# An attention and FFN layer: the FFN split into three stages, |w| sums of w2 and w3 moved beside it, a key and value ring of six spaces

**Trace summary.** One profiled execution on the slowest core, in us unless ns is written; L12 is line 12 of the kernel. 1 busy time (PEld: TensorE's weight loads), 2 busy tenths in 40 slices (PEclk: granted clock), 3 DMA queues, 4 the chain that ended last, 5 costly groups with the idle time before them and its releaser, 6 DMA issues.

```text
span 4309.3 us, 54194 instructions; the slowest of 8 cores (4282.0 to 4309.3 us)
## 1 busy us (share of the span) xinstructions
PE 3972.5 (92%) x17922; PEld 1781.2 (41%) x17922; DVE 2647.2 (61%) x4358; ACT 949.1 (22%) x2410; POOL 167.2 (4%) x228
## 2 busy tenths in 40 slices
PE   7999699979698979787999799999999999999997
PEld 2444244424243434233444344444444444444443
DVE  5416788777878776768866654454454554454546
ACT  3432333222323232534531100000000000000000
POOL 0001000010000001011100000000000000000000
PEclk8889899989899989899999799999999999999999
DMA  7879666888688889896764131231221221321312
GB/s 232 261 207 291 215 204 195 276 260 274 187 259 260 280 277 302 275 307 197 245 232 130 40 117 59 69 96 52 88 88 59 88 83 55 98 73 56 107 59 78
DMA packets 272309, 725.21 MB, mean 168 GB/s; under 512 B 30880, under 2 KB 31136, under 8 KB 262560
## 3 DMA queue, kind: packets, MB, share of 16 engines
q1 hardware_dynamic: 192848, 476.35, 36.1%
q0 software_dynamic: 51712, 197.15, 14.0%
q10 hardware_dynamic: 27472, 48.26, 3.0%
HBM read 644.04 MB, written 77.60 MB: 167 GB/s over the span
## 4 chain that ended last, share of the span: by engine, by line
PE 60%; DVE 15%; DMA 14%; issue 4%; DVEq 4%; ACT 2%; SPq 1%; ACTq 1%; POOL 0%; POOLq 0%
PE bank L692 14%; PE bank L694 14%; PE bank L634 6%; PE bank L635 6%; PE bank L636 6%; DVE pair L829 4%; DMA gam<-w 4%; PE bank L715 3%; PE bank L717 3%; PE pair L717 3%; PE pair L715 3%; DMA kv<-k_h 3%; DMA kv<-v_h 3%; DVE sc L832 3%; DVE ab L860 2%
## 5 line engine op out<-in xcount | busy, mean ns | idle before, releaser
L634 PE MATMUL bank<-ws,xs 128*128 128x512 bf16 x3072 | 1204.4, 392 | 247.5 <-DVE ws L809 207.7
L635 PE MATMUL bank<-ws,xs 128*128 128x512 bf16 x3072 | 1204.4, 392 | 0.0
L636 PE MATMUL bank<-ws,xs 128*128 128x512 bf16 x3072 | 1202.3, 391 | 0.0
L692 PE MATMUL bank<-xs,q 128*128 128x512 bf16 x2816 | 1069.6, 380 | 1.7 <-DVE xs L814 1.7
L694 PE MATMUL bank<-xs,q 128*128 128x512 bf16 x2816 | 1069.4, 380 | 0.0
L634 PEld LDWEIGHTS bank<-ws,xs 128*128 128x128 bf16 x3072 | 307.8, 100 | 669.0 <-issue 363.5
L636 PEld LDWEIGHTS bank<-ws,xs 128*128 128x128 bf16 x3072 | 308.6, 100 | 388.6 <-issue 72.0
L635 PEld LDWEIGHTS bank<-ws,xs 128*128 128x128 bf16 x3072 | 307.5, 100 | 370.0 <-issue 62.5
L860 DVE SCALAR_TENSOR_TENSOR ab<-kv,sc,ab 128x128 f32<-128x128 f32 x1440 | 391.9, 343 | 72.6 <-DMA kv<-v_h 72.3
L692 PEld LDWEIGHTS bank<-xs,q 128*128 128x128 bf16 x2816 | 276.1, 98 | 335.2 <-issue 4.4
L694 PEld LDWEIGHTS bank<-xs,q 128*128 128x128 bf16 x2816 | 276.0, 98 | 333.3 <-issue 2.4
(11 more groups left out here) (77 smaller groups left out, 2242.6 us busy)
## 6 DMA issues: line engine op xcount, KB each, us to landing
gam<-w SPq DMA_DIRECT2D x528, 256.0 KB, 6.8
fw<-w SPq DMA_DIRECT2D x264, 512.0 KB, 4.1
kv<-k_h POOLq DMA_DIRECT2D x56, 1024.0 KB, 12.6
xs<-xs_h SPq DMA_DIRECT2D x56, 1024.0 KB, 15.1
kv<-v_h POOLq DMA_DIRECT2D x56, 1024.0 KB, 8.7
kv<-k_h POOLq DMA_DIRECT2D x40, 768.0 KB, 9.4
kv<-v_h POOLq DMA_DIRECT2D x40, 768.0 KB, 7.9
stg<-xT SPq DMA_DIRECT2D x64, 256.0 KB, 6.2
```

The lines of the kernel that those rows point to most:

```text
L634: e.matmul(bk, xs_ap(tb, 0, j), w_ap(ci, 0), start=(i == 0), stop=False)
L635: e.matmul(bk, xs_ap(tb, 0, j), w_ap(ci, 1), start=False, stop=False)
L636: m = e.matmul(bk, xs_ap(tb, 1, j), w_ap(ci, 0), start=False, stop=(i == n - 1))
L692: e.matmul(bk, qw, ap(xs, hf * 16384 + j * 128, [[4096, 4], [1, 128]]), start=(j == 0), stop=False)
```

**Old kernel.**

| | before |
|---|---|
| measured times, three runs | 4336.63, 4751.77, 4792.43 us |
| profiled execution, its own time | 4310.88 us |
| span of its slowest core | 4309.3 us (cores: 4282.0 to 4309.3 us) |
| TensorE (PE) matmuls busy | 92% |
| VectorE (DVE) busy | 61% |
| ScalarE (ACT) busy | 22% |
| DMA moved | 725.21 MB, mean 168 GB/s |

**Computes.**

```python
def attention(x):                      # 16 heads of 128
    q = rmsnorm(x @ wq.T + bq, gq); k = rmsnorm(x @ wk.T + bk, gk); v = x @ wv.T + bv
    # 16 shifts along the sequence, 5 rolls of the channels of q mixed by w_mix
    scores = einsum('cblhd,bslhd->blhsc', q_all, k[:, idx]) * D ** -0.5
    attn = softmax(einsum('blhsc,c->blhs', scores, w_mix[0]))
    return einsum('blhs,bslhd->blhd', attn, v[:, idx]).reshape(B, L, H * D) @ wo.T + bo

def quantize(w):                       # needs the sum of |w| over the whole matrix first
    gamma = mean(abs(w))
    return clip(round(w / (gamma + 1e-8)), -1, 1)

def ffn(x):                            # w1, w2: 5632 x 2048, w3: 2048 x 5632
    x1 = x @ quantize(w1).T
    x2 = x @ quantize(w2).T
    return (sigmoid(x1) * x2) @ quantize(w3).T

x = layernorm(x + attention(x))
x = layernorm(x + ffn(x))
```

**Modification.**

- The |w| sums of w2 and w3 leave the attention part: only the 176 tiles of w1 remain there, two to a slot. Those of w2 and w3 are taken in the FFN's first two stages, in 176 tiles of twice the size.
- The FFN goes through all of w1 first (sigmoids to DRAM), then all of w2 (sigmoids back, the gated layer to DRAM), then the second product in 8 passes (half of the tokens, 512 output columns), each accumulating over all 44 chunks in PSUM. w3 is fetched and quantized twice, once for each half of the tokens.
- The residual rows go to DRAM and come back during the second product.
- The ring of keys and values has six spaces of two blocks in place of three of four; the bytes are the same.

```diff
+KVN, KVB = 6, 2
-        k = -(-n // 4)
+        k = -(-n // KVB)
...
-GT = 528
+GT = 176
...
-for _v in range(2, NSLOT - 34):
+for _v in range(8, NSLOT - 34):
-    for _i in range(0 if _busy else 4):
+    for _i in range(0 if _busy else 2):
...
+FIRST = [(0, 0), (1, 0), (0, 1), (1, 1)] + [(g, hf) for g in range(2, 2 * NC) for hf in range(2)]
+PASSES = [(hf, ds) for hf in range(2) for ds in range(4)]
+NB = len(PASSES) * (NC // 2)
+FW = ([(w, c, h) for w in (0, 1) for c in range(NC) for h in range(2)]
+      + [(2, m, i) for i in range(len(PASSES)) for m in range(NC // 2)])
+G2T = 176
+G2_W2, G2_W3 = (0, 38), (38, 84)
...
-    kv = sb("kv", 6144, at=o_acc + 16384)
+    kv = sb("kv", KVN * KVB * 512, at=o_acc + 16384)
...
+        def second(i):
+            hf, ds = PASSES[i]
+            for c in range(NC):
+                if c % 2 == 0:
+                    e.wait_ge(dv_fq, FW_N[(2, c // 2, i)] + 1)
+                if ds == 0:
+                    n = NC * hf + c
+                    e.wait_ge(hd_ld[n % 8], 16 * (n // 8 + 1))
+                for t in range(4):
+                    if c == 0 and i >= 2:
+                        e.wait_ge(dv_ad, 4 * (i - 2) + t + 1)
+                    elif c == 0 and i == 1 and t == 0:
+                        e.wait_ge(dv_mu, 2 * NC)
+                    bk = bank[((0, 1, 6, 7), (2, 3, 4, 5))[i % 2][t]]
+                    hd = hid[(NC * hf + c) % HR]
+                    qw = ap(q3[(NC // 2 * i + c // 2) % 4], (c % 2) * 512, [[1, 512]])
+                    e.matmul(bk, ap(hd, t * 256, [[1, 128]]), qw, start=(c == 0), stop=False)
+                    m = e.matmul(bk, ap(hd, t * 256 + 128, [[1, 128]]), qw, start=False, stop=(c == NC - 1))
...
+        for g in range(2, 2 * NC):
+            first(g, 0)
+            first(g, 1)
...
+        for i in range(len(PASSES)):
+            second(i)
...
+        def sigmoid(g, hf):
...
+            e.activation(ap(sg[g % 3], hf * 512, [[1, 512]]), bank[(2, 3, 4, 5)[n % 4]],
+                         ACT.Sigmoid).then_inc(ac_sg, 1)
+            if hf == 1:
+                e.wait_ge(ac_sg, n + 1)
+                e.dma_start(out=dap(sg_h, g * 131072, [[1024, 128], [1, 1024]]),
+                            in_=sg[g % 3][:]).then_inc(sg_st[g % 3], 16)
...
+            for i in G2.get(g, []):
+                e.wait_ge(g2_ld[i % 4], 16 * (i // 4 + 1))
+                gt = ap(gam2, (i % 4) * 1024, [[1, 1024]])
+                e.activation(gt, gt, ACT.Abs, accum_out=gacc2[:, i:i + 1]).then_inc(ac_g2, 1)
...
+        for k in range(NB):
+            if k + 8 < NB:
+                fw_in(NF1 + k + 8)
+            while nh < min(HR, 16 + 3 * k):
+                hd_in(nh)
+                nh += 1
+            if 12 <= k < 20:
+                row_in(k - 12)
```

More of the change, by code:

```diff
@@ L339 @@
 AO_N = {k: i for i, k in enumerate(AO)}
[L342 to L348, removed]
-PROD_AT = {k: p for p, k in PROD.items()}
-FW_N = {f: i for i, f in enumerate(FW)}
-GC = 4
+NC = 44
+FIRST = [(0, 0), (1, 0), (0, 1), (1, 1)] + [(g, hf) for g in range(2, 2 * NC) for hf in range(2)]
+N1 = {k: i for i, k in enumerate(FIRST)}
+PASSES = [(hf, ds) for hf in range(2) for ds in range(4)]
+NB = len(PASSES) * (NC // 2)
+FW = ([(w, c, h) for w in (0, 1) for c in range(NC) for h in range(2)]
+      + [(2, m, i) for i in range(len(PASSES)) for m in range(NC // 2)])
+FW_N = {f: i for i, f in enumerate(FW)}
+NF1 = 4 * NC
+PROD_AT = {k: p for p, k in PROD.items()}
+G2T = 176
+G2_W2, G2_W3 = (0, 38), (38, 84)
+G2 = {}
+for _w, (_a, _b) in enumerate((G2_W2, G2_W3)):
+    for _i in range(88):
+        G2.setdefault(_a + (_b - _a) * _i // 88, []).append(88 * _w + _i)
+G2_RED = {41: 1, 84: 2}
+G2_THR = {42: 1, 86: 2}
+HR = 48
 def ap(t, off, dims, p0=0, np_=128):
@@ L382, in build_nc @@
     p_h = nc.dram_tensor("p_h", [4, 8, 128, 512], F32).ap()
+    r_h = nc.dram_tensor("r_h", [8, 128, 2048], F32).ap()
+    sg_h = nc.dram_tensor("sg_h", [NC, 128, 1024], F32).ap()
+    hd_h = nc.dram_tensor("hd_h", [2, NC, 128, 1024], BF16).ap()
     base = (nc._sbuf_addr_for_side("left") + 63) // 64 * 64
@@ L414, in build_nc @@
     lnrs2 = sb("lnrs2", 16, at=o_gacc + 1024 + 768 + 64)
+    gacc2 = sb("gacc2", G2T)
+    o_xs = o[0]
     xs = sb("xs", 32768, BF16)
+    o_sc = o[0]
+    sc = sb("sc", 2048)
+    gam = sb("gam", 2048)
     o_acc = o[0]
@@ L426, in build_nc @@
     pad = sb("pad", 544)
[L427 to L431, removed]
-    qa = sb("qa", 1024, BF16, at=o_w + 2048 * 14)
[L433 to L436, removed]
+    assert o_sc == o_xs + 65536 and o_stg == o_w + RW * 2048
+    fw0 = sb("fw0", 4096, at=o_sc)
+    fw = sb("fw", 4096, at=o_w + 2048 * 16)
+    q12 = [sb("q12_%d" % i, 2048, BF16, at=o_w + 2048 * s) for i, s in enumerate((10, 12, 0))]
+    q3 = [sb("q3_%d" % i, 1024, BF16, at=o_w + 2048 * s) for i, s in enumerate((8, 9, 0, 1))]
+    qa = sb("qa", 1024, BF16, at=o_w + 2048 * 14)
+    sg = [sb("sg%d" % i, 1024, at=o_w + 2048 * (2 + 2 * i)) for i in range(3)]
+    hst = [sb("hst%d" % i, 2048, BF16, at=o_stg + 4096 + 4096 * i) for i in range(2)]
+    gam2 = sb("gam2", 4096, at=o_acc + 49152)
+    hid = [sb("hid%d" % i, 1024, BF16, at=o_acc + 49152 + 2048 * i if i < 8 else o_xs + 2048 * (i - 8))
+           for i in range(HR)]
+    row = [sb("row%d" % i, 2048, at=at) for i, at in enumerate(
+        [o_acc + 8192 * i for i in range(6)] + [o_w + 2048 * 4, o_w + 2048 * 10])]
     es = ExitStack()
@@ L459, in build_nc @@
     cst_ld = [sem("cst_ld%d" % i) for i in range(5)]
-    kv_ld = [sem("kv_ld%d" % i) for i in range(3)]
+    kv_ld = [sem("kv_ld%d" % i) for i in range(KVN)]
     dv_s = sem("dv_s")
@@ L493, in build_nc @@
     ac_sg = sem("ac_sg")
+    sg_st = [sem("sg_st%d" % i) for i in range(3)]
+    sg_ld = [sem("sg_ld%d" % i) for i in range(3)]
     dv_mu = sem("dv_mu")
@@ L496, in build_nc @@
     dv_sl = sem("dv_sl")
+    hd_st = [sem("hd_st%d" % i) for i in range(2)]
+    hd_ld = [sem("hd_ld%d" % i) for i in range(8)]
+    g2_ld = [sem("g2_ld%d" % i) for i in range(4)]
+    ac_g2 = sem("ac_g2")
+    rh_st = sem("rh_st")
+    rw_ld = [sem("rw_ld%d" % i) for i in range(8)]
     pe_g2 = sem("pe_g2")
+    pe_o = sem("pe_o")
     dv_ad = sem("dv_ad")
@@ L540, in wait_ev, with wait_g2 @@
             e.wait_ge(dv_q, q_count(u - 2))
+    def wait_g2(e, i, c):
+        if c < NC - 1:
+            e.wait_ge(pe_g2, (NC - 1) * i + c + 1)
+        else:
+            e.wait_ge(pe_o, 4 * i + 4)
     def q_count(u):
@@ L696, in first @@
             m.then_inc(pe_g1, 1)
[L698 to L718, removed]
+        def second(i):
[16 more added lines that the diff above has]
+                    m = e.matmul(bk, ap(hd, t * 256 + 128, [[1, 128]]), qw, start=False, stop=(c == NC - 1))
+                    if c == NC - 1:
+                        m.then_inc(pe_o, 1)
+                if c < NC - 1:
                     m.then_inc(pe_g2, 1)
@@ L740, in _ @@
                 tr_x2(tb)
[L741 to L746, removed]
+        first(0, 1)
+        first(1, 1)
+        for g in range(2, 2 * NC):
+            first(g, 0)
+            first(g, 1)
+            if g in G2_RED:
+                w = G2_RED[g]
+                e.wait_ge(dv_g, 2 * w + 1)
+                e.matmul(bank[6][:, 0:1], ones[:], gcol[:, w:w + 1], start=True, stop=True).then_inc(pe_g, 1)
+        for i in range(len(PASSES)):
+            second(i)
     @bl.vector
@@ L898, in soft_b, with finish_stats @@
             e.tensor_tensor(s2, s2, ap(mx, 0, [[1, 32], [0, 16]]), ALU.mult).then_inc(dv_sb, 1)
[L900 to L903, removed]
+        def finish_stats(tb, st_t, mv_t, rs_t, done):
             e.drain(fusable=True)
@@ L909, in stats, with norm @@
             e.reciprocal(rs_t[:, 2 * tb:2 * tb + 1], rs_t[:, 2 * tb:2 * tb + 1]).then_inc(done, 1)
-        def norm(tb, mv_t, rs_t, ready, done):
+        def stats(tb):
+            e.drain(fusable=True)
+            for ds in range(4):
+                e.bn_stats(lnst[:, tb * 24 + ds * 6: tb * 24 + ds * 6 + 6], acc_ap(ds, tb))
+            finish_stats(tb, lnst, lnmv, lnrs, dv_ln)
+        def norm(tb, rows, mv_t, rs_t, ready, done):
             e.wait_ge(ready, tb + 1)
-            a4 = ap(acc, tb * 512, [[4096, 4], [1, 512]])
@@ L914, in norm, with threshold @@
             e.drain(fusable=True)
-            e.tensor_scalar(a4, a4, mv_t[:, 2 * tb:2 * tb + 1], rs_t[:, 2 * tb + 1:2 * tb + 2],
+            e.tensor_scalar(rows, rows, mv_t[:, 2 * tb:2 * tb + 1], rs_t[:, 2 * tb + 1:2 * tb + 2],
                             ALU.subtract, ALU.mult).then_inc(done, 1)
+        def threshold(w):
+            e.wait_ge(pe_g, w + 1)
+            e.tensor_scalar(gcol[:, w:w + 1], bank[6][:, 0:1], 1.0 / (HID * DM), EPS_FFN, ALU.mult, ALU.add)
+            e.drain(fusable=True)
+            e.tensor_scalar(th[:, w:w + 1], gcol[:, w:w + 1], 0.5, None, ALU.mult)
+            e.tensor_scalar(th[:, 4 + w:5 + w], gcol[:, w:w + 1], -0.5, None, ALU.mult).then_inc(dv_g, 1)
@@ L918, in quant @@
```

(235 more changed lines are left out.)

80 lines of the change are left out of this document (39 added, 41 removed).

**Outcome.** Change in run time: -3.9%.

The changed kernel took 4155.07 us (median of four runs; 4147.41, 4152.66 and 4157.48 in its undisturbed ones). The ratio to the kernel before, over undisturbed runs, is 0.9614, with a 95% interval of 0.9518 to 0.971.

The account below looks back on a forecast made before the run. The prediction held that the order of arrival of data, not one engine's work, sets the attention part's time. Tiles 115 plus ring 100 less 50 returning gave 165 us; 4311 - 165 is about 4150 us, range 4050 to 4270.

Parts of the forecast that it names:

- The strongest way to slower: FFN's third stage: its transfers starve TensorE in each pass, attention's waits only change names; about 4400 us (slower by over 2%: 0.07).
- the ring's term: Attention part: blocks asked for earlier and DMA engines less full save a third to half of 258 us, say 100 us.
- The tiles: Attention part: taking out 352 of 528 \|w\| tiles saves two thirds of their 172 us in the chain, about 115 us.
- The 50 us that were to come back: Attention part: some 50 us of the saving return as other waits, VectorE being already busy over 70% of the stretch.
- The base: Whole kernel: the 4311 us before the change, from which the prediction subtracted its 165 us of saving.

**Why the prediction came out as it did.**

The main cause of the measured gain is that 352 of 528 |w| tiles, 92 MB, left the attention part: with them put back alone the changed kernel lost 101 us of the 143 us (4276 to 4133 us, as medians of the dies' cores). The ring of six spaces is the rest: with the ring of three put back alone it lost 38 us. With both put back, 145 us were lost, so the FFN in three stages neither gave nor took time, to within about 5 us.

**What held.** The forecast of 4150 us, counted down from the profiled execution's 4311 us, met 4147 to 4157 us, and the place was right: the attention part ended 157 us earlier and the FFN's length changed by 2 us (medians of the eight cores). PE did 4173 matmuls in 900 us of the FFN where it had done 4172, at granted clock 1.00. The strongest way to slower that was named, that transfers of the third stage starve TensorE, did not happen: in the 90 us with the DMA engines 0.93 busy PE was busy 89.97 us, and over the FFN it stood 2.3 us before quantized weights.

**The step that failed: the size of the ring's term.** The chain gave 6% of the span, 258 us, to blocks of keys and values, and the prediction took 100 us of it for earlier requests and emptier DMA engines. The ring was worth 38 us. What it could reach was the standing of the engines that read it: between three and six spaces VectorE's waits for blocks fell by 40 us (125.8 to 85.7) and ScalarE's wait for blocks of values by 40 us (150.6 to 110.4), and the chain still gave 4% and 3% to these blocks afterwards. A share of the chain says on what the end hung, not what goes away when a part of it is made shorter.

**The tiles: near in size, incomplete in mechanism.** 115 us were forecast and 101 measured. The prediction told it as ScalarE standing, in program order, before tiles, with VectorE's split and TensorE behind it. Runs showed two halves. With the 352 tiles fetched, but neither waited for nor summed by ScalarE, 56 us of the 101 were already lost: the DMA share between 300 and 1900 us rose from 0.70 to 0.84, and other loads were late (VectorE's waits for keys and values went from 85.7 to 110.6 us, and its wait for ScalarE's halves of the weights, which come by DMA, from 177.0 to 210.4). With ScalarE standing before them as well, that last wait went to 263.4 us and the kernel lost 45 us more. The sums as work cost little: 352 of them without a transfer added 11 us, and VectorE's wait for ScalarE was 186.2 us there. Fetching w1's 176 tiles at the old pace, four to a slot, changed nothing (4142 to 4151 us), so the count of bytes is the cause and not the pace. One rival to the traffic is left in part: SyncE's queue stood 471.3 us before arriving tiles in the run that only fetched them, with loads of weights behind it. Against w1's tiles at the old pace, though, VectorE's wait there grew by 46 us before keys and values, which come by another queue, and by only 10 us before the weights (medians of eight cores).

The Trainium skill says the same of such queues, on the page "DMA: Bandwidth & Descriptors", section "Issuing engines are not separate DMA queues": transfers begun by ScalarE, SyncE or GpSimd run on the same 16 DMA engines and interleave. The traces agree: the |w| tiles are issued by SyncE and the blocks of values by GpSimd, and the blocks' landing went from 6.6 to 8.6 us with the tiles put back.

**The 50 us that were to come back were not there.** The prediction held that saved waits would turn into others, VectorE being busy over 70% of the stretch. The two parts alone make 139.6 us and both together 145.5, so neither ate from the other. VectorE's busy time between 220 and 2050 us rose from 1327 to 1455 us: it had room. The sum came out at 165 us against about 143 because this deduction offset most of what the ring was overrated by. That the time was met to within 5 us was therefore luck: the saving was too large by some 22 us, and it was counted down from a base that was 9 to 23 us too high, as the next paragraph tells.

**The base.** The forecast was counted from the profiled execution, not from the quoted median of 4751.77 us, and should have said that outright; against that median it would read as a gain of 13%, and the like-for-like ratio is 0.9614. The profiled execution was itself 9 to 23 us above most other undisturbed runs of the kernel before (4288 to 4302 us). Why is not shown: two of its cores had a low granted clock at the beginning, as the last section tells, but one of the two began its FFN no later than the others.

One reading carried over all of these runs: VectorE's waits for ScalarE's halves of the weights and for blocks of keys and values, added up, were 262.7 us in the changed kernel, 262.1 with w1's tiles at the old pace, 257.2 with sums but no transfers, 290.1 with the ring of three, 321.0 with tiles fetched only, 362.4 with tiles fetched and summed. The differences, -1, -6, 27, 58 and 100 us, stand beside losses of 3, 11, 38, 56 and 101 us. As medians of the eight cores they are 10, 11, 34, 60 and 102 us. The parts of the sum shift between runs of the same time (the wait for ScalarE is 177.0 in the changed kernel and 198.9 with w1's tiles at the old pace), so the sum is the better reading. It supports the account rather than proving it.

What stays open is how the 56 us divide between keys, values and weights beyond these waits; no run delayed one of these alone.

**What to carry to other kernels.**

Where a stretch has the DMA engines 0.8 busy and several engines waiting a little for loads, look for bytes that need not be fetched there: moved to a stretch bound by matmuls, with the DMA engines 0.25 busy, they cost nothing to within about 5 us, and here that paid 101 us. Price a finer ring by its consumers' own waits for it, not by the ring's share of the chain: here the waits fell by 40 us, the kernel by 38, and the share had been 258. When one engine both sums and feeds others in program order, separate its work, its wait and its traffic by a run each before blaming one of them: the work was the least of the three.

**What the runs showed of the hardware.**

In the kernel before, one core ran the same busy stretch slower than another on its die. Core 5 (columns: length, busy us and count of PE, PEld, DVE, ACT, POOL, then granted clock, DMA share, GB/s):

```profile
80.00:120.00 40.00, 39.49 (x152) 16.17 (x151) 25.98 (x42) 17.65 (x45) 0.00 (x0) 0.81 0.84 265
120.00:160.00 40.00, 40.00 (x154) 16.61 (x153) 24.52 (x39) 21.76 (x54) 0.00 (x0) 0.81 0.76 228
160.00:200.00 40.00, 40.00 (x154) 16.53 (x152) 9.61 (x16) 17.62 (x48) 0.00 (x0) 0.81 0.97 292
...
280.00:320.00 40.00, 40.00 (x187) 18.14 (x186) 8.09 (x13) 15.34 (x42) 0.00 (x0) 1.00 0.55 161
```

and core 7:

```profile
80.00:120.00 40.00, 34.20 (x150) 14.75 (x149) 25.68 (x42) 17.32 (x45) 0.00 (x0) 0.96 0.83 244
120.00:160.00 40.00, 35.02 (x162) 15.44 (x161) 23.96 (x39) 20.25 (x50) 0.00 (x0) 1.00 0.75 232
160.00:200.00 40.00, 40.00 (x187) 18.16 (x186) 11.81 (x18) 21.28 (x53) 0.00 (x0) 1.00 0.99 321
```

PE is busy all of the 40 us from 160 on in both, but core 5 does 154 matmuls at a granted clock of 0.81, where core 7 does 187 at 1.00, the upper of the two levels (2.4 GHz); 0.81 is neither level. Core 5 was busy 39.49 of the 40 us before 120 and core 7 only 34.20, but for nearly the same count of matmuls (152 and 150): core 5 was at 0.81 already, and looks busier because it is slower. What set it off is not shown. Nor is what it cost: core 5 began its FFN at 2445.3 us, 17 us after the median of the cores, but core 4, with 0.81 and 154 matmuls in the same two stretches, began at 2424.8, before the median.

The Trainium skill tells of such a rate on the page "TensorE: Matmul & The Clock Gate", Part 1: a limiter that takes a whole die to 13/16 of the clock once three of its cores run dense matmuls, and holds it while the load lasts. The 0.81 fits its figure. Two things do not fit: here it held cores 4 and 5 from 160 to 200 us while 6 and 7, of the same die, had 1.00; and all eight cores ran the FFN at clock 1.00, with 0.216 to 0.217 us a matmul from 2500 to 3400 us in the profiled execution of the kernel before.
